# A ring of broadcast chunk weights: four slots of one tile instead of two slots of a pair

## What was changed

The ring has the same memory, but four semaphores instead of two, one for each tile. SyncE waits for one earlier multiplication per tile, not per pair, issues the two transfers of the first tile ahead of the two of the second, and VectorE waits for the two transfers of each tile. To make room for two more semaphores, some that counted links within one engine are merged (`cv_sl_link` and `rt_link` into `dv_link`, `xfa_link` and `va_link` into `gp_link`), with the waits' values changed to fit.

```diff
-        wt_in = [sem(f"wt_in{i}") for i in range(2)]
+        wt_in = [sem(f"wt_in{i}") for i in range(4)]
...
                         def weight_tiles_in(i, a):
 
-                            if i >= 1 or a >= 2:
-                                sp.wait_ge(p3_mul, 1 + (b * HEADS + i) * NT + 2 * a - 2)
-                                sp.sem_inc(s_held, 1)
-                            for k in range(2):
-                                for odd in range(2):
+                            for odd in range(2):
+                                t = 2 * a + odd
+                                if i >= 1 or t >= 4:
+                                    sp.wait_ge(p3_mul, 1 + (b * HEADS + i) * NT + t - 3)
+                                    sp.sem_inc(s_held, 1)
+                                for k in range(2):
                                     row = weight_rows[i % 2, odd * CQ + 2 * a + k, :]
                                     sp.dma_start(weight_ring[a % 2][HD * k:HD * k + HD, odd, :],
-                                                 row.partition_broadcast(HD)).then_inc(wt_in[a % 2], 16)
+                                                 row.partition_broadcast(HD)).then_inc(wt_in[t % 4], 16)
...
                 def weigh(i, t):
 
                     a, odd = divmod(t, 2)
-                    if odd == 0:
-                        dve.wait_ge(wt_in[a % 2], ((h0 + i) * 2 + a // 2 + 1) * 64)
+                    dve.wait_ge(wt_in[t % 4], ((h0 + i) * 2 + t // 4 + 1) * 32)
                     dve.tensor_tensor(EE[i % 2][:, t, :], EE[i % 2][:, t, :], weight_ring[a % 2][:, odd, :],
                                       ALU.mult).then_inc(p3_mul, 1)
```

More of the change, by code:

```diff
@@ L55 @@
 ROUTE_STEPS = 20
+GP_STEPS = 1 + GROUPS * (NT - 3)
+BATCH_STEPS = LINK_STEPS + ROUTE_STEPS
 TILES1 = NT + E1
@@ L324, in layer_program @@
         xf_low = sem("xf_low")
-        xfa_link = sem("xfa_link")
         xfa_out = sem("xfa_out")
@@ L331, in layer_program @@
         tr_out = sem("tr_out")
-        cv_sl_link = sem("cv_sl_link")
+        dv_link = sem("dv_link")
         cv_ctx = sem("cv_ctx")
@@ L378, in layer_program @@
         cb_full = sem("cb_full")
-        va_link = sem("va_link")
+        gp_link = sem("gp_link")
         rt_full = sem("rt_full")
-        rt_link = sem("rt_link")
         rt_sig_in = sem("rt_sig_in")
@@ L591, in rows_back @@
                                          y_rows[:, 4 * g:4 * g + 4, :]).then_inc(ye_in, 16)
-                        sp.wait_ge(rt_link, (b + 1) * ROUTE_STEPS)
+                        sp.wait_ge(dv_link, (b + 1) * BATCH_STEPS)
                         sp.sem_inc(s_held, 1)
@@ L1305, in experts @@
                 mm.then_inc(xr_ps, 1)
-                pe.wait_ge(rt_link, b * ROUTE_STEPS + 6)
+                pe.wait_ge(dv_link, b * BATCH_STEPS + LINK_STEPS + 6)
                 pe.matmul(banks(1, E1, P), route["ones"], in_all, start=True, stop=True)
@@ L1748, in gates @@
             def gates(b):
-                step = Chain(dve, cv_sl_link, b * LINK_STEPS + CONV_STEPS)
+                step = Chain(dve, dv_link, b * BATCH_STEPS + CONV_STEPS)
                 dve.wait_ge(s_mod, 1)
@@ L1765, in convolution @@
             def convolution(b):
-                step = Chain(dve, cv_sl_link, b * LINK_STEPS)
+                step = Chain(dve, dv_link, b * BATCH_STEPS)
                 dve.wait_ge(cv_ctx, b + 1)
@@ L2074, in mixture @@
                 wide = banks(4, 4 * BANK).rearrange("p (t d) -> p t d", t=NT)
-                dve.reciprocal(rsl[:, :], wide[:, :, P]).then_inc(cv_sl_link, 1)
-                dve.wait_ge(cv_sl_link, b * LINK_STEPS + CONV_STEPS + GATE_STEPS + 1)
+                dve.reciprocal(rsl[:, :], wide[:, :, P]).then_inc(dv_link, 1)
+                dve.wait_ge(dv_link, b * BATCH_STEPS + CONV_STEPS + GATE_STEPS + 1)
                 dve.tensor_tensor(slot_tok[:, :, :], wide[:, :, 0:P], rsl[:, :].unsqueeze(2).to_broadcast([P, NT, P]),
@@ L2103, in mixture @@
                 dve.wait_ge(cb_full, b + 1)
-                dve.reciprocal(rsl[:, :], wide[:, :, P]).then_inc(cv_sl_link, 1)
-                dve.wait_ge(cv_sl_link, b * LINK_STEPS + CONV_STEPS + GATE_STEPS + 2)
+                dve.reciprocal(rsl[:, :], wide[:, :, P]).then_inc(dv_link, 1)
+                dve.wait_ge(dv_link, b * BATCH_STEPS + CONV_STEPS + GATE_STEPS + 2)
                 dve.tensor_tensor(xn[:, :, :], wide[:, :, 0:P], rsl[:, :].unsqueeze(2).to_broadcast([P, NT, P]),
-                                  ALU.mult).then_inc(cv_sl_link, 1)
-                dve.wait_ge(cv_sl_link, b * LINK_STEPS + CONV_STEPS + GATE_STEPS + 3)
+                                  ALU.mult).then_inc(dv_link, 1)
+                dve.wait_ge(dv_link, b * BATCH_STEPS + CONV_STEPS + GATE_STEPS + 3)
                 residual(b, 1, xn[:, :, :], rows_of(b, 3))
             def experts(b):
-                step = Chain(dve, rt_link, b * ROUTE_STEPS)
+                step = Chain(dve, dv_link, b * BATCH_STEPS + LINK_STEPS)
                 wide = [P, NT, E1]
@@ L2274, in _ @@
                 pool.tensor_tensor(xfa[:, :, 0:P], xn[:, :, :], norm_aff[:, 0, :].unsqueeze(1).to_broadcast([P, NT, P]),
-                                   ALU.mult).then_inc(xfa_link, 1)
-                pool.wait_ge(xfa_link, b + 1)
+                                   ALU.mult).then_inc(gp_link, 1)
+                pool.wait_ge(gp_link, b * GP_STEPS + 1)
                 pool.tensor_tensor(xfa[:, :, 0:P], xfa[:, :, 0:P], norm_aff[:, 1, :].unsqueeze(1).to_broadcast([P, NT, P]),
@@ L2303, in _ @@
                             if t:
-                                ins.then_inc(va_link, 1)
-                                pool.wait_ge(va_link, (b * GROUPS + g) * (NT - 3) + NT - 2 - t)
+                                ins.then_inc(gp_link, 1)
+                                pool.wait_ge(gp_link, b * GP_STEPS + 1 + g * (NT - 3) + NT - 2 - t)
                         ins.then_inc(s["later"], 1)
@@ L2328, in _ @@
                 pool.sem_inc(s_held, 1)
-                pool.wait_ge(rt_link, b * ROUTE_STEPS + 17)
+                pool.wait_ge(dv_link, b * BATCH_STEPS + LINK_STEPS + 17)
                 pool.sem_inc(s_held, 1)
```

## The computation

```python
kc = k.reshape(B, NH, C, SPLIT, HD)              # 16 heads, C = 16 chunks of 64 keys
scores = jnp.einsum('bhqd,bhckd->bhcqk', q, kc) * scale
w = softmax(scores, axis=-1)                     # within a chunk
chunk_out = jnp.einsum('bhcqk,bhckd->bhcqd', w, vc)
sum_w = w.sum(axis=-1, keepdims=True)
combined = (chunk_out * sum_w).sum(axis=2)
out = combined / (sum_w.sum(axis=2) + 1e-09)
```

## The kernel as it stood

| what | us |
|---|---|
| time, median of 3 runs (2387.73 to 2403.1) | 2394.54 |
| the profiled execution's own time | 2391.32 |
| its span | 2389.4 |
| TensorE busy | 2035.7 (85%) |
| VectorE busy | 1417.3 (59%) |
| ScalarE busy | 1000.6 (42%) |
| weighing tiles (line 1854), 256 times 1217 ns | 308.9 |
| VectorE idle ahead of it until a transfer of weights landed, 42 times | 103.0 |
| TensorE idle ahead of line 791 until a tile was weighed | 69.3 |
| chain of waits: transfers of weights into the ring | 8% of the span |
| chain of waits: transfers of `r_rows` to DRAM | 5% of the span |

### One profiled run, no edit

One profiled execution on the slowest core, in us unless ns is written; L12 is line 12 of the kernel. 1 busy time (PEld: TensorE's weight loads), 2 busy tenths in 40 slices (PEclk: granted clock), 3 DMA queues, 4 the chain that ended last, 5 costly groups with the idle time before them and its releaser, 6 DMA issues.

```text
span 2389.4 us, 31619 instructions
## 1 busy us (share of the span) xinstructions
PE 2035.7 (85%) x10080; PEld 1173.6 (49%) x10080; DVE 1417.3 (59%) x2400; ACT 1000.6 (42%) x1422; POOL 569.0 (24%) x543
## 2 busy tenths in 40 slices
PE   6899999986896899997868999999869779999975
PEld 3444444433683555555634444444337645555554
DVE  5677777854516576662357777777553366566422
ACT  2444444441233666652225444444312245656511
POOL 0000000000000487685110000000000026787832
PEclk7899999999786899998859999999979879999988
DMA  2266665566200000000413656666670000000015
GB/s 87 58 144 144 135 141 136 127 148 163 101 1 5 5 10 5 1 1 28 133 50 77 143 133 139 147 143 144 143 224 2 1 9 5 5 6 1 1 48 151
DMA packets 84844, 187.98 MB, mean 79 GB/s; under 512 B 17697, under 2 KB 46754, under 8 KB 83106
## 3 DMA queue, kind: packets, MB, share of 16 engines
q1 hardware_dynamic: 83650, 183.76, 31.2%
q0 software_dynamic: 1024, 2.10, 0.3%
HBM read 178.47 MB, written 8.91 MB: 78 GB/s over the span
## 4 chain that ended last, share of the span: by engine, by line
PE 44%; DMA 14%; DVE 14%; issue 10%; ACT 9%; SPq 5%; POOL 3%; DVEq 0%; ACTq 0%; POOLq 0%
DMA V<-weight_rows 8%; PE PS L761 5%; DMA weight_rows<-r_rows 5%; PE PS L901 4%; PE PS L941 3%; PE PS L961 3%; PE PS L791 3%; SPq L509 3%; DVE EE L1854 3%; PE PS L944 3%; PE PS L1132 2%; DVE mx L1824 2%; PE PS L856 2%; PE PS L729 2%; POOL Esum L2320 2%
## 5 line engine op out<-in xcount | busy, mean ns | idle before, releaser
L1824 DVE TENSOR_REDUCE mx<-PS 128x8 f32<-128x512 f32 x512 | 330.2, 684 | 191.4 <-PE PS L729 186.8
L1454 ACT ACTIVATE EE<-PS 128x1024 f32<-128x1024 f32 x256 | 262.0, 1023 | 284.2 <-PE PS L751 283.1
L1854 DVE TENSOR_TENSOR EE<-EE,V 128x1024 f32<-128x1024 f32 x256 | 308.9, 1217 | 103.5 <-DMA V<-weight_rows 103.0
L791 PE MATMUL PS<-EE,Vlater 128*64 128x512 f32 x1024 | 281.3, 630 | 70.1 <-DVE EE L1854 69.3
L2320 POOL TENSOR_TENSOR Esum<-Esum,EE 128x512 f32<-128x512 f32 (+3 forms) x320 | 337.0, 1082 | 16.8 <-POOL Esum L2320 10.7
L1956 DVE TENSOR_REDUCE mrow<-PS 128x1 f32<-128x512 f32 (+3 forms) x384 | 206.3, 552 | 128.0 <-PE PS L904 100.4
L2274 POOL TENSOR_TENSOR U<-xn,norm_aff 128x1024 f32<-128x1024 f32 x2 | 4.7, 2355 | 1163.9 <-DVE QA L2245 1163.9
L746 PE MATMUL PS<-QA,KA 128*128 128x512 f32 x512 | 200.3, 473 | 9.0 <-ACT EE L1454 7.9
L729 PE MATMUL PS<-KA,QA 128*128 128x512 f32 x512 | 182.1, 434 | 8.2 <-DVE KB L1808 2.7
L1531 ACT ACTIVATE EE<-PS 128x1024 f32<-128x1024 f32 (+2 forms) x192 | 139.3, 738 | 117.3 <-PE PS L944 114.7
L751 PE MATMUL PS<-QB,KB 80*128 80x512 f32 x512 | 164.7, 403 | 0.0
(11 more groups left out here) (304 smaller groups left out, 3433.8 us busy)
## 6 DMA issues: line engine op xcount, KB each, us to landing
V<-weight_rows SPq DMA_DIRECT2D x512, 256.0 KB, 5.0
EE<-in_w SPq DMA_DIRECT2D x48, 192.0 KB, 2.7
V<-in_Wg SPq DMA_DIRECT2D x4, 1024.0 KB, 6.2
EE<-in_Wu SPq DMA_DIRECT2D x4, 1024.0 KB, 11.4
EE<-in_Wd SPq DMA_DIRECT2D x4, 1024.0 KB, 13.3
sorted_out<-U SPq DMA_DIRECT2D x12, 256.0 KB, 3.1
wo<-in_wo SPq DMA_DIRECT2D x5, 512.0 KB, 4.1
wq_s<-in_wq SPq DMA_DIRECT2D x17, 128.0 KB, 2.9
```

The lines of the kernel that those rows point to most:

```text
L791: mm = pe.matmul(PS[HD * half:HD * half + HD, bank * BANK:(bank + 1) * BANK], V0[i // GH % 2][:, t, :], EE[i % 2][:, t, half * BANK:(half ...
L1454: act.activation(EE[i % 2][:, t, :], banks(0), ACT.Exp, scale=QSCALE).then_inc(s["p2_exp"], 1)
L1824: dve.tensor_reduce(mx[:, t, half * 8:half * 8 + 8], banks(5 + x % 2, BANK).rearrange("p (c k) -> p c k", c=8), AX, ALU.max).then_inc(s["p ...
L1854: dve.tensor_tensor(EE[i % 2][:, t, :], EE[i % 2][:, t, :], weight_ring[a % 2][:, odd, :], ALU.mult).then_inc(p3_mul, 1)
```

## Forecast, written ahead of the run

The prediction took the chain of waits through row and weight transfers in the first layer's attention as the bound. Ordinary heads' 28 us plus stage ends' 12 us, 40 us off 2394.5, gave 2354 us, 2332 to 2382 in 8 of 10 cases.

## On the chip

New time over old: 0.9758, so faster.

The kernel with the change takes 2339.64 us (median of 4 runs, 2333.37 to 2342.1) against 2398.82 us before (4 runs, 2387.73 to 2404.45): ratio 0.9758, 95% interval 0.9725 to 0.9792, 59 us less. The profiled execution took 2338.79 us, its span is 2336.9 us (2389.4 us before).

A forecast was written before the change was run, and what follows sets the result against it.

The forecast's parts named there:

- The main cause: First layer's attention: half a pair should land about 2.4 us sooner, covering VectorE's 1.49 us wait in an ordinary head.
- Ordinary heads: First layer's attention, heads away from the stage ends: 1.0 us gained in each of 28 heads, 28 us.
- The ends of the passes: End of each attention stage: two heads start 2.4 us earlier each, last tile 1.2 us earlier; 12 us for two stages.
- The way to the other side: TensorE in 28 attention heads: clock granted 0.93, not 1.00, costs 55 us, ending about 2410 us; no separate chance given.

## Review

### Why the direction was right and the size too small

The forecast was 2354 us, 40 us less than before; the change took off 59 us.

**The main cause, as forecast.** In every head of the first layer's attention VectorE stood still until a pair of weight tiles had landed, and the change removes that wait from all but the last heads of each pass: 103.0 us of VectorE's idle time became 41.1 us, and the kernel went from 2398.82 to 2339.64 us. In the head that ends at 331.94 us of the trace before the pair's transfers were issued at 316.47 us, 5.90 us before VectorE was ready at 322.37 us, but needed 7.4 us: it waited 1.49 us. A tile's two transfers need 4.8 us by the trace after, at the end of a pass, where a wait ends on them (issued at 529.98 us, weighing from 534.77 us; queue, then VectorE). That is 2.6 us less than the pair; the forecast had 2.4 us:

```profile
529.98 14.06 SPq L510 DMA_DIRECT2D V<-weight_rows  x16
```

```profile
534.77 1.23 DVE L1854 TENSOR_TENSOR EE<-EE,V 128x1024 f32<-128x1024 f32 x1 [4.34 <-DMA V<-weight_rows]
```

**Two remedies, each of which is enough.** The change lets a tile be used once its own two transfers are there (wait by tile), and lets half of a pair be reloaded one multiplication earlier, so that less stands ahead of the next head's rows (reload by tile). The prediction priced the first and named the second only in passing. Two runs, each with one part of the change alone, showed that they are alternatives. The needs are those measured above where a wait ended on the transfers, the rest is read in the same head of each trace:

| kernel | rows issued to weights issued, us | lead of the weights' issue over the first weighing, us | needed, us |
|---|---|---|---|
| before | 5.58 | 5.90, then a wait | 7.4 |
| reload by tile alone: 2352.0 us | 2.70 | 8.69 | 7.4 |
| wait by tile alone: 2348.09 us | 5.12 | 6.27 | 4.8 |
| both: 2339.64 us | 2.72 | 8.68 | 4.8 |

With either part alone the lead exceeds the need, and the time from one head to the next falls for most heads to the same 30.5 and 28.9 us in turn in all three kernels, so that the second remedy has nothing left to remove there. The halves alone gained 46 and 50 us against their own runs of the kernel before, not 59 us divided between them.

**Ordinary heads: the term held.** It was put at 1.0 us in each of 28 heads; the 24 head periods from head 0 to 12 of both passes gained 27.1 us, 1.1 us each. That it came so close is partly luck, as the 1.0 us was chosen and not worked out: single periods gained 0.4 to 3.3 us, and one lost 0.8 us. VectorE's longer waits did not pass through in full; TensorE was busy for about 28 of a head's 29 to 32 us, as forecast.

**The ends of the passes: the term that was mis-sized.** They were put at 12 us, and with the 4 of the 28 ordinary heads that lie in the same stretches at 16 us; they measured 32.1 us. Two things were priced too low.

The first are the periods from head 12 to 13 and from 13 to 14. There TensorE has no projections to make: from head 12 to 13 it is busy for 26.64 us of the 27.57 us after the change, and the period before was 31.65 us. So VectorE's waits for weights, which were 1.97, 2.88, 2.15 and 2.21 us in the four such periods of both passes, passed through almost in full and not at 1.0 us each. The four periods gained 12.3 us, close to the 9.2 us of these waits and the 3.8 us by which three sets of chunk sums had run longer, at a lower granted clock, than the 3.64 us they take at 1.00. In the chain of waits before, 468.69 to 481.05 us is nothing but SyncE and the two transfers:

```profile
468.69 0.27 SPq L498
...
469.68 3.97 DMA weight_rows<-r_rows
...
475.68 5.37 DMA V<-weight_rows
...
481.08 1.24 DVE EE L1854
...
482.45 1.65 PE PS L791 x4
484.10 4.64 PE PS L761 x32
```

The second is what follows, put at 12 us: from head 14's chunk sums to head 15's the two passes gained 9.2 us, and from there to the last weighing 10.5 us. The sum had the start of two heads and the last tile; it left out that tiles further on in a head wait there too. In the first pass VectorE's wait for head 14's last two tiles was 4.85 us before, and 0.62 and 1.02 us with the change. After head 15's chunk sums the transfers moved 185 GB/s instead of 149 GB/s, and 43.09 us became 38.16 us.

**The way to the other side: the opposite happened.** The fear was that TensorE, working more densely, would be granted a lower clock, as in the 0.93 of a window that began at 361.52 us. That mean mixed stretches: up to 452.38 us the clock was 1.00, in the pass's remaining heads 0.93 to 0.96, and behind the pass, from 586.09 us, where TensorE was busy for 14.83 of 33.91 us, 0.64. After the change, with less idling, heads 12 to 15 ran at 1.00 instead of 0.95. Two of the three sets of chunk sums there had taken 5.17 and 4.71 us (at 0.70 and 0.77), and each took 3.64 us with the change. Over the first layer's attention TensorE was busy for 14.4 us less in all; how much of that is the clock's is not separated. It is not the main cause: with the semaphores merged alone and the old ring the clock in heads 12 to 15 was 0.99, and they still took 87.88 us, against 78.70 us with the change (from:to us, busy of each engine, TensorE's clock, DMA share, GB/s):

```profile
452.70:540.58 87.88, 76.86 (x369) 34.39 (x369) 56.34 (x85) 35.60 (x42) 0.00 (x0) 0.99 0.63 146
```

**A loss elsewhere is not tied to the ring.** The last stretch, from the last weighing to the end, was 623.05 us in the trace before and 630.18 us after; but with the merged semaphores alone, whose ring is the old one, it was 632.17 us. There is one trace of each kernel, and the merged semaphores alone made no difference to the whole time (2393.62 against 2397.99 us), so what made these 7 us stays open.

### What to carry to other kernels

When a wait ends on a transfer, write down two numbers: how long the data need from issue to landing, and how much earlier they could be issued. Finer slots improve both, and either may be enough alone, so the gains of the two do not add. Price the stretches in which the busiest engine has less to do separately: there the loop through the transfers sets the period, and a saving passes through almost in full.

### What the runs showed of the hardware

The four row transfers of a head carry 64 KB together, and yet from their first issue to the next weights' issue it took a median of 5.2 us in heads 1 to 13 (4.9 to 6.1 us) with 1 MB issued just ahead of them on the same queue, and 2.8 us (2.7 to 4.0 us) when half of that megabyte had been issued some 5 us before. The Trainium skill ("DMA: Bandwidth & Descriptors", section "Queues, rings and completion order") says that a transfer engine consumes its ring in order and that a transfer's semaphore increment lands only after every earlier write of that engine. The traces agree: 5.12 us with the pair still ahead and only the wait by tile, 2.70 us with its half out of the way and only the reload by tile.

The rows' data itself came late, by the records of single packets in the traces. In the head whose rows were issued at 310.89 us in the trace before, the first of the rows' 32 packets of 2 KB began 2.83 us after the rows' first issue; with the change it was 0.75 us in the same head. That is 2.1 of the 2.9 us between the two kernels; the rest lies between the last packet and the next issue (1.50 and 0.60 us).
